# The first three stages of a two-layer language tower merged into one, with the token embedding two chunks ahead

### What does this kernel compute?

```python
def _pos_graph(seq_inputs):
    si = seq_inputs[:, :, None]
    mask = si != 0
    equal = si == si.transpose(0, 2, 1)
    tril = jnp.tril(jnp.ones((si.shape[1], si.shape[1]), dtype=jnp.float32))
    rel = equal.astype(jnp.float32) * tril
    rel = rel * mask.astype(jnp.float32) * mask.transpose(0, 2, 1).astype(jnp.float32)
    norm = rel.sum(-2, keepdims=True)
    norm = jnp.where(norm == 0, 1.0, norm)
    return rel / norm

def _get_pos_emb(seq_inputs, emb_table):
    seq_mask = seq_inputs != 0
    length = seq_mask.sum(1, keepdims=True)
    coo = jnp.arange(seq_inputs.shape[1])[None, :] * seq_mask
    pos_index = (length - coo) * seq_mask
    return emb_table[pos_index]          # table of T + 1 = 129 rows, 64 wide

A_in = _pos_graph(seq_inputs)
pe = _get_pos_emb(seq_inputs, emb_table)
nrm = jnp.sqrt(jnp.sum(pe * pe, axis=1, keepdims=True))   # over the tokens
pe = pe / jnp.maximum(nrm, EPS)
h_n = jnp.einsum('bth,oh->bto', pe, W_in)
pe = jnp.einsum('bji,bjh->bih', A_in, h_n) + b_oah
...
h = _L0_tok_ref(x, ...)
h = h + _L0_attn_ref(_layernorm(h, axis=-1), ...)
h = h + _L0_ffn_ref(_layernorm(h, axis=-1), ...)
h = h + _L1_attn_ref(_layernorm(h, axis=-1), ...)
h = h + _L1_ffn_ref(_layernorm(h, axis=-1), ...)
```

### What does the change do?

The three stages become one, `front_stage`, with one block. The tokens have a semaphore of their own, so that the index computation waits for them alone; the broadcasts of index and tokens come in two parts, the first of which holds chunks 0 and 1, and the token broadcast is issued after the index is ready. The three-part table follows when the other early loads are in. The embedding of chunk c + 2 is issued behind the projection of chunk c; even and odd sequences of a chunk are written to the two halves of the 128 output partitions (column halves of the array), so that copy, square and sum work on 128 x 256 elements and not on 64 x 512. The norm no longer divides the embedding: its inverse scales a copy of `w_in` for each sequence. ACT takes the root with its own function, in place of POOL's power; POOL compares the tokens, by an int32 subtraction, in place of DVE's exclusive or. Scaling and bias of the output are one operation for each sequence. Angles and sines, masks, phase and weight transposes are placed between the chunks, ACT copies the transposed weights and the larger products, and the weights for the products are loaded ahead of the others. The setup of the table, the helpers and some declarations are left out below.

```diff
+def front_stage(nc, S, A, L, pairs, products):
+    NP2 = CH // 2
...
+        differ = sb("differ", [128, 2, CH, T], I32)
+        graph = sb("graph", [128, 2, CH, T])
+        pe_sb = sb("pe_sb", [128, 2, NP2, T])
+        pe_sq = sb("pe_sq", [128, 2, NP2, T])
+        nrm = sb("nrm", [128, 2, NP2])
+        w_scaled = sb("w_scaled", [128, 2, NP2, D])
...
+            def prepare():
+                st = set_st
...
+                dve.wait_ge(x_in, 16)
+                dve.wait_ge(iotas_made, 1)
...
+                do(V.tensor_scalar(S.maskT[:, :], xT_i[:, :], 0.0, None, ALU.not_equal))
+                dve.wait_ge(early_in, 16 * len(early))
+                dve.wait_ge(masks_made, 1)
...
+                st.mark("table")
+                dve.wait_ge(w_turned, 1)
...
+            def mark(c):
+                r = c % 2
+                hot_st.start(dve, c)
+                tok = bass.ds(c * W, W)
+                dve.wait_ge(idx_in[0 if c < 2 else 1], 16)
+                if c >= 2:
+                    dve.wait_ge(embedded, c - 1)
+                hot_st.done(V.tensor_scalar(onehot[:, r, :], S.idx_bc[:, tok], S.iota_part[:, 0:1], None, ALU.is_equal))
+                hot_st.done(V.tensor_scalar(onehot_last[:, r, :], S.idx_bc[0:3, tok], float(T), None, ALU.is_equal))
+                hot_st.mark("one-hot")
+                hot_st.end()
+            def connect(c):
+                r = c % 2
+                graph_st.start(dve, c)
+                dve.wait_ge(compared, c + 1)
+                if c >= 2:
+                    dve.wait_ge(gathered, c - 1)
+                graph_st.done(V.scalar_tensor_tensor(graph[:, r, :, :], differ[:, r, :, :], 0.0,
+                                                     bc(S.triG[:, :].unsqueeze(1), [128, CH, T]), ALU.is_equal, ALU.mult))
+                graph_st.mark("graph")
+                graph_st.end()
+            def sum_squares(c):
+                norm_st.start(dve, c)
+                dve.wait_ge(squared, c + 1)
+                if c >= 2:
+                    dve.wait_ge(scaled, c - 1)
+                norm_st.done(V.reduce_sum(nrm[:, c % 2, :], pe_sq[:, c % 2, :, :], AX.X))
+                norm_st.mark("summed")
+            def scale(c):
+                r = c % 2
+                dve.wait_ge(rooted, c + 1)
+                norm_st.do(V.tensor_scalar(nrm[:, r, :], nrm[:, r, :], 1e-12, None, ALU.max))
+                norm_st.do(V.reciprocal(nrm[:, r, :], nrm[:, r, :]))
+                if c >= 2:
+                    dve.wait_ge(projected, c - 1)
+                V.tensor_tensor(w_scaled[:, r, :, :], bc(S.w_inT[:, :].unsqueeze(1), [128, NP2, D]),
+                                bc(nrm[:, r, :].unsqueeze(2), [128, NP2, D]), ALU.mult).then_inc(scaled, 1)
+                norm_st.end()
+            def finish(c):
+                st = fin_st
+                st.start(dve, c)
+                out = S.ps[4 + c % 2][:, 0:CH * (D + 1)].rearrange("p (k d) -> p k d", d=D + 1)
+                dve.wait_ge(gathered, c + 1)
+                st.do(V.reciprocal(wgt[:, :], out[:, :, D]))
+                st.do(V.tensor_tensor(wgt[:, :], wgt[:, :], S.maskT[:, c * CH:c * CH + CH], ALU.mult))
+                for k in range(CH):
+                    st.done(V.scalar_tensor_tensor(S.h[:, c * CH + k, :], out[:, k, 0:D], wgt[:, k:k + 1], S.b_oah[:, :],
+                                                   ALU.mult, ALU.add))
+                st.mark("taken")
+                st.wait()
+                measure_h(nc, S, st, c, stats)
+                st.mark("measured")
+                st.end()
+            prepare()
+            mark(0)
+            mark(1)
+            angles()
+            sum_squares(0)
+            connect(0)
+            scale(0)
+            for c in range(NCH):
+                if c + 2 < NCH:
+                    mark(c + 2)
+                if c > 0:
+                    finish(c - 1)
+                if c + 1 < NCH:
+                    sum_squares(c + 1)
+                    connect(c + 1)
+                    scale(c + 1)
+                if c == 0:
+                    copy_sines()
+                    masks()
+                if c == 1:
+                    copy_phases()
+                if c == NCH - 2:
+                    weigh_outputs()
+            finish(NCH - 1)
+            dve.wait_ge(stat_rooted, 1)
+            late_st.done(V.reciprocal(S.rstd[:, :], S.rstd[:, :]))
+            put_products()
+            sp.dma_start(x_row[:, :], A["x"]).then_inc(x_in, 16)
             for dst, src in early:
                 sp.dma_start(dst, src, allow_slow_non_contiguous=True).then_inc(early_in, 16)
+            set_st.after(sp, "idx")
             sp.dma_start(A["idx_scratch"], idx_bf[:, :]).then_inc(idx_out, 16)
             sp.wait_ge(idx_out, 16)
+            for k, (lo, hi) in enumerate(parts):
+                sp.dma_start(S.idx_bc[:, lo * T:hi * T].rearrange("p (b t) -> p b t", t=T),
+                             A["idx_scratch"][lo:hi, :].partition_broadcast(128)).then_inc(idx_in[k], 16)
+                sp.dma_start(S.x_bc[:, lo * T:hi * T].rearrange("p (b t) -> p b t", t=T),
+                             A["x"][lo:hi, :].partition_broadcast(128)).then_inc(xbc_in[k], 16)
+            for dst, src in products:
+                sp.dma_start(dst, src, allow_slow_non_contiguous=True).then_inc(products_in, 16)
+            for dst, src in pairs:
+                sp.dma_start(dst, src, allow_slow_non_contiguous=True).then_inc(weights_in, 16)
+            sp.wait_ge(zeros_made, 1)
+            for r in range(0, S.slots, 128 * 32):
+                sp.dma_start(A["slot_x"][r:r + 128 * 32, :].rearrange("(p n) d -> p n d", p=128),
+                             S.zeros[:, :].rearrange("p (n d) -> p n d", d=D)).then_inc(zeroed, 16)
+            sp.wait_ge(idx_in[1], 16)
+            sp.wait_ge(xbc_in[1], 16)
+            sp.wait_ge(products_in, 16 * len(products))
+            sp.wait_ge(weights_in, 16 * len(pairs))
+            sp.wait_ge(zeroed, 16 * (S.slots // 4096))
...
+            G.memset(S.zeros[:, :], 0.0).then_inc(zeros_made, 1)
+            set_st.after(pool, "columns")
+            for c in range(NCH):
+                pool.wait_ge(xbc_in[0 if c < 2 else 1], 16)
+                if c >= 2:
+                    graph_st.after(pool, "graph", c - 2)
+                G.tensor_tensor(differ[:, c % 2, :, :], S.x_bc[:, c * W:c * W + W].rearrange("p (b t) -> p b t", t=T),
+                                bc(S.xT[:, c * CH:c * CH + CH].unsqueeze(2), [128, CH, T]), ALU.subtract).then_inc(compared, 1)
...
+            def embed(c):
+                r = c % 2
                 hot_st.after(pe, "one-hot", c)
+                if c >= 2:
+                    pe.wait_ge(squared, c - 1)
                 for k in range(3):
+                    for a in range(2):
+                        M(S.ps[r][D * a:D * a + D, 0:NP2 * T].rearrange("p (j t) -> p j t", t=T), S.emb3[:, k, :],
+                          onehot[:, r, :].rearrange("p (j a t) -> p j a t", a=2, t=T)[:, :, a, :], start=(k == 0), stop=False)
+                for a in range(2):
+                    last = M(S.ps[r][D * a:D * a + D, 0:NP2 * T].rearrange("p (j t) -> p j t", t=T), S.emb_last3[:, :],
+                             onehot_last[:, r, :].rearrange("p (j a t) -> p j a t", a=2, t=T)[:, :, a, :], start=False, stop=True)
+                last.then_inc(embedded, 1)
+            def project(c):
+                r = c % 2
+                pe.wait_ge(copied, c + 1)
+                pe.wait_ge(scaled, c + 1)
+                if c > 0:
+                    pe.wait_ge(hn_copied, c)
+                for j in range(NP2):
+                    for a in range(2):
+                        rows = slice(D * a, D * a + D)
+                        last = M(S.ps[2 + a][:, D * j:D * j + D], pe_sb[rows, r, j, :], w_scaled[rows, r, j, :], start=True, stop=True)
                 last.then_inc(projected, 1)
+            def gather(c):
+                r = c % 2
+                pe.wait_ge(hn_copied, c + 1)
                 graph_st.after(pe, "graph", c)
+                if c >= 2:
                     fin_st.after(pe, "taken", c - 2)
                 for k in range(CH):
                     last = M(S.ps[4 + r][:, (D + 1) * k:(D + 1) * (k + 1)], graph[:, r, k, :], S.hn[:, r, k, :],
                              start=True, stop=True)
                 last.then_inc(gathered, 1)
...
+            def turn_weights():
+                pe.wait_ge(products_in, 16 * len(products))
+                pe.wait_ge(squared, NCH)
...
+            def multiply():
+                pe.wait_ge(wT_copied, 4)
+                late_st.after(pe, "lnbb")
...
+            nc.tensor.transpose(S.ps[6][:, 0:D], w_in[:, :, :].rearrange("p a d -> p (a d)"), idn[0:D, 0:D]).then_inc(w_turned, 1)
+            set_st.after(pe, "table")
+            embed(0)
+            embed(1)
+            for c in range(NCH):
+                project(c)
+                if c + 2 < NCH:
```

(159 more changed lines are left out.)

507 lines of the change are left out of this document (143 added, 364 removed).

### What does the profiler show before the change?

How to read it: one execution, slowest core, us unless ns; L and a number is a source line. 1 busy time by engine, 2 the same in 40 slices (tenths; PEclk the granted TensorE clock), 3 DMA queues, 4 the chain that set the end, 5 groups by cost and what they waited for, 6 DMA issues and landing times. The chain is left out here.

```text
span 754.0 us, 11878 instructions
## 1 busy us (share of the span) xinstructions
PE 492.3 (65%) x4133; PEld 351.6 (47%) x4134; DVE 505.5 (67%) x1676; ACT 234.6 (31%) x426; POOL 249.3 (33%) x327
## 2 busy tenths in 40 slices
PE   0598599500029653423779998565677768999997
PEld 0366467400027543312668783232344343777676
DVE  4688443499967858787367881376888853576666
ACT  0122132591005252100113330133444544444441
POOL 2122032175900007757445654566562000000000
PEclk9999999855559855565559998967978987999998
DMA  4035000000000096000025551011010000000000
GB/s 174 17 65 223 1 2 1 0 0 0 0 1 1 1 191 172 26 20 24 17 57 133 128 114 36 14 22 22 18 21 9 2 2 0 8 8 8 15 8 15
DMA packets 62169, 29.75 MB, mean 39 GB/s; under 512 B 48187, under 2 KB 59227, under 8 KB 61342
## 3 DMA queue, kind: packets, MB, share of 16 engines
q1 hardware_dynamic: 41118, 20.60, 10.7%
q10 hardware_dynamic: 16896, 4.20, 2.5%
q0 software_dynamic: 4096, 4.20, 2.2%
HBM read 17.44 MB, written 11.54 MB: 38 GB/s over the span
## 5 line engine op out<-in xcount | busy, mean ns | idle before, releaser
L1322 POOL DMA_INDIRECT slot_x<-xn,slot_u x64 | 63.9, 999 | 97.2 <-DVE slot_u L1263 78.3
L1778 POOL DMA_INDIRECT yg<-slot_y,slot_u x64 | 62.0, 969 | 28.7 <-issue 18.2
L2172 PE MATMUL banks<-w,hid 128*128 128x64 f32 x512 | 65.1, 281 | 0.0
L2172 PEld LDWEIGHTS banks<-w,hid 128*128 128x128 f32 x512 | 60.7, 195 | 7.2 <-issue 7.2
L2060 DVE TENSOR_TENSOR parts<-banks,share 128x512 f32<-128x512 f32 x32 | 34.4, 1074 | 36.3 <-PE banks L2172 36.3
L1035 PE MATMUL banks<-ident,qk_rows 128*128 128x128 f32 x32 | 6.1, 322 | 74.7 <-PEq L764 74.7
L1602 POOL COPY w1e<-w 64x128 f32 x128 | 39.4, 308 | 41.0 <-PE banks L1494 24.3
L2232 ACT ACTIVATE hid<-banks,b 128x512 f32<-128x512 f32 x64 | 40.3, 684 | 34.8 <-PE banks L2163 34.8
L1507 PE MATMUL banks<-w2e,hidT 128*128 128x64 f32 x256 | 35.7, 290 | 6.2 <-DVE hidT L1578 6.2
L1035 PEld LDWEIGHTS banks<-ident,qk_rows 128*128 128x128 f32 x32 | 3.9, 159 | 75.7 <-issue 75.0
L1821 PE MATMUL banks<-x3T,qkT 64*128 64x512 f32 (+1 forms) x96 | 30.4, 717 | 12.8 <-DVE h L1739 9.6
(11 more groups left out here) (384 smaller groups left out, 1257.7 us busy)
## 6 DMA issues: line engine op xcount, KB each, us to landing
slot_x<-zeros SPq DMA_DIRECT2D x4, 1024.0 KB, 7.0
w<-in_w SPq DMA_DIRECT2D x2, 2048.0 KB
xs<-slot_x SPq DMA_DIRECT2D x32, 128.0 KB, 2.4
slot_y<-ys ACTq DMA_DIRECT2D x32, 128.0 KB, 1.9
x_bc<-in_x SPq DMA_DIRECT2D x1, 2048.0 KB
idx_bc<-idx_scratch SPq DMA_DIRECT2D x1, 1024.0 KB, 4.7
slot_x<-xn,slot_u POOLq DMA_INDIRECT x64, 2.1
yg<-slot_y,slot_u POOLq DMA_INDIRECT x64, 2.5
```

Source lines behind the costliest of these rows:

```text
L1322: nc.gpsimd.indirect_dma_start(A["slot_x"], bass.IndirectOffsetOnAxis(ap=S.slot_u[:, j, b:b + 1], axis=0), S.xn[:, b, :], None).then_inc(s ...
L1778: nc.gpsimd.indirect_dma_start(yg[:, j, b, :], None, A["slot_y"], bass.IndirectOffsetOnAxis(ap=S.slot_u[:, j, b:b + 1], axis=0)).then_inc( ...
L2172: last = M(y_bank(k)[:, D * e:D * e + D], hid[:, r, e, T * k:T * k + T], S.w2_1[:, e, :], start=False, stop=(e == E1 - 1))
```

### How long did it take before?

| | us |
|---|---|
| median of three runs | 756.47 |
| lowest and highest | 752.91, 758.19 |
| the profiled execution | 755.7 |
| its span | 754.0 |

### Faster or slower?

Faster: a run takes 3.2% less time than it did.

| | before | after |
|---|---|---|
| median, us | 755.06 | 730.45 |
| lowest to highest, us | 752.91 to 758.19 | 730.33 to 733.65 |
| span of the profiled execution, us | 754.0 | 728.6 |

Each median is of four runs; those of before are the three on record and one more. The time after is 0.9681 of the time before (95% interval 0.9657 to 0.9705): 24.6 us less. The prediction had 732 us, with a range from 723 to 742.

A forecast was written before the change was run, and what follows sets the result against it. Setup, a chunk chain between DVE and PE, and a serial tail were taken to bound the first 94.04 us; first projection at 18, last gather near 62, next stage near 70 us, 24 us earlier: 756.5 - 24 = 732 us, range 723 to 742.

The forecast's parts named there:

- Setup: the first projection at 18 us, 13 us earlier: Work ahead of the first projection: it was to start at 18 us instead of 30.94 us, 13 us earlier.
- The start of the index: In setup, the tokens alone, without the other early loads, should be there at about 3 us.
- the table: In setup, the table was to be split by about 11 us.
- the angles and the first scaling: Last part of setup: angles and ACT's table loads still ahead of the first scaling, with first projection put at 18 us.
- Chunks: 5.3 us, so that the last gather ends near 62 us: The loop of chunks: 5.3 us each instead of 6.38, with the last gather ending near 62 us instead of 78.8.
- 1 us each at best: PE in a chunk: projection and embedding on two halves of the array, at best 1 us each; gather stays about 2.
- VectorE's work was to fall from about 6.0 to 4.4 us: VectorE (DVE) per chunk: loses comparison, half the sum of squares, over half the division, one output pass; 6.0 to 4.4 us.
- POOL's comparison: 1.6 us, hidden, with some of it stalling VectorE: Token comparison in the chunks: 512 elements should take POOL 1.6 us, hidden, but some of it stalls VectorE.
- Tail: 8 us from the last gather on: Last gather, near 62 us, to projection stage, near 70 us: transposes moved ahead, copies split, two block ends gone.
- The multiplications: Product multiplications in the tail, after the last gather: they took almost 5 us.
- The way to the other side: POOL's int32 comparison takes 6 us or more, blocks DVE, chunks take 9 us, total 765 us; slower had chance 0.02.
- another rhythm of the throttle: Behind 100 us, a different rhythm of throttling could take some microseconds; no chance of its own given.

### Why was the prediction right, and where its terms missed?

**The main cause.** The kernel is 24.6 us faster because its projection stage starts at 68.4 us and not at 94.0 us; what follows, 660 us, did not change. Three stretches ahead of it became shorter: setup by 9.8 us, the chunks (first projection to last gather) by 7.7 us, the tail (last gather to next stage) by 8.1 us. Four parts of this were put back one at a time, and each is the same work placed otherwise, so that it overlaps more. With the tokens made to wait for all early loads again, the next stage started 5.5 us later. With the weights of the products turned only after the last chunk, it started 3.9 us later, and the tail alone was 5.8 us longer. With the matmuls of the embedding's two column halves one half after the other, it started 3.0 us later. With the embedding one chunk ahead and not two, it started 1.9 us later (the stretch from the first projection on was 3.6 us longer, but the first projection came 1.7 us earlier). These amounts need not add up, and no single part carries the gain. Not put back were the rest of the new order in setup (4.3 us or a little more), VectorE's shorter work in a chunk, the projection on two row halves, and the block ends and split copies of the tail; what each of these brings is not shown, but for one: the comparison of tokens, moved from VectorE to POOL, brought nothing (the next stage started 0.6 us earlier with it back on VectorE).

**Setup: the first projection at 18 us, 13 us earlier.** It came at 21.14 us, 9.8 us earlier. The start of the index was right (2.54 us for about 3), and so was the table (split at 11.4 us for about 11). The term that was too small is the angles and the first scaling, which the prediction took at the length that they have alone. They ran beside POOL's comparison of tokens: two steps of the angles took 0.93 and 0.98 us and the first scaling 1.09 us, where the same operations otherwise took 0.17, 0.18 and 0.29 us. With the comparison taken off POOL the first projection came at 18.95 us. One step of the index was blocked too (1.66 us beside POOL's clearing of 2048 columns, 0.27 us otherwise), but that cost little or nothing: behind it VectorE still waited 1.0 us for the loads of the table.

**Chunks: 5.3 us, so that the last gather ends near 62 us.** A steady chunk took 5.08 us and the last gather ended at 61.3 us. Before, TensorE's sequence filled the chunk: a gather, an embedding and a projection followed one another with only 0.47 us between projection and gather, and projection to projection was 6.38 us. VectorE's own sequence was 5.84 us, so a chunk of 5 us needed both to fall. On TensorE, projection and embedding took 1.06 and 1.13 us, where the prediction had 1 us each at best. That the embedding's halves run side by side is shown: alternating, six matmuls of 256 columns took 0.85 us; one half after the other, three did. The Trainium skill, TensorEngine Tiling (Array Packing), section Key Properties, says that different tiles can load weights and multiply in parallel; by that rule, the trace of the alternating order agrees. VectorE's work was to fall from about 6.0 to 4.4 us: it fell to 4.35 us, plus 0.73 us in which it was blocked, and that sequence of 5.08 us is now the bound. With the comparisons given eight buffers, so that none ran beside a scaling in the later chunks, the chunk fell from 5.08 to 4.35 us.

**Why 61.3 came so near to 62.** In part by luck. From the first projection to the last gather the prediction had 44 us (18 to 62), and it took 40.2: 3.8 us too long there, 3.1 us too early in setup, and the two nearly cancel. The 44 us do not follow from its own chunk either: eight chunks of 5.3 us from 18 us on end at 60.4 us, and the other 1.6 us have no term.

**POOL's comparison: 1.6 us, hidden, with some of it stalling VectorE.** It took 1.04 us, and its stall was as dear as what it saved: the scaling of the weights took 1.02 us beside it and 0.29 us without it, 0.73 us lost for 0.67 us of comparison removed. With the comparison back on VectorE the chunk took 5.07 us, for 5.08. The prediction named the stall but gave it no price: it counted the 0.67 us among VectorE's savings, and the 0.9 us between its 4.4 us of work and its 5.3 us of chunk happened to be enough for the 0.73 us. The Trainium skill, SBUF — State Buffer, section Who interferes with whom, says that a VectorE instruction with two inputs from SBUF contends with a GpSimd instruction that reads SBUF, and that the one issued first blocks the other for its whole length. SBUF is the on-chip memory that holds the tiles here, and GpSimd is the engine called POOL in the rows. The rows agree: the comparison started 0.17 us before the scaling, and the scaling ended 0.15 us after it. The sum of squares, with one input, kept its 0.40 us amid the comparisons when these were given eight buffers and ran in a row.

**Tail: 8 us from the last gather on.** It took 7.1 us, where it was 15.2: the transposes ahead of the last gather and ScalarE's copies beside it let the multiplications start at 61.24 us, right behind the last gather, and not 7.5 us behind it. The multiplications still took almost 5 us.

**The way to the other side** was that POOL's comparison takes 6 us or more and makes every chunk 9 us long. It took 1.04 us, less than the 1.6 us that the prediction had worked out from 0.78 us for 256 float elements. (Chunks of 9 us would have given about 762 us by the prediction's own sum, not 765.) The fear of another rhythm of the throttle did not come true either: TensorE's mean granted clock over the execution was 0.81 before and 0.80 after, and the part behind the change kept its length.

### What carries over to other kernels?

Cut a stage's time at marks that both traces have (first projection, last gather, next stage), and price start, steady turn and tail apart; a gain of 25 us here was three gains of 8 to 10 us with different causes. When work moves from VectorE to GpSimd, ask what VectorE runs at the moment when it will start: here the release of a buffer started it just ahead of an operation with two SBUF inputs, in each of four chunks, and the move paid nothing. Freeing it from that release made the steady chunk 0.73 us shorter but brought new collisions near the start, and only 0.5 us was left of the gain; so look for operations beside which such work blocks nothing, and measure the turn.

### What did the runs show of the hardware that I had not expected?

- A VectorE operation of 128 x 5 elements, 0.17 us alone, took 0.93 us beside a GpSimd comparison of 1.04 us, and one of 32 x 128, 0.27 us alone, took 1.66 us beside a GpSimd memset of 1.80 us. Each of them ended within 0.1 us of the end of the GpSimd operation: a small operation that was blocked waited for the whole rest of the other.
- Operations with a scalar and two tensors were blocked too: three of 128 x 37 elements, 0.66 us together alone, took 2.28 us beside GpSimd's first two comparisons in the kernel that turns the product weights late.
- The start of a kernel depends on such meetings. In that same kernel, whose setup has the code of the kernel after, the second part of the tokens landed later: the third comparison started at 21.05 us and not at 19.81, the first scaling at 19.97 us took 0.29 us and not 1.09, and the first projection came 0.7 us earlier.
- The projection's eight matmul records (four products, two records each) on two row halves took 1.12 us, both when the halves alternated and when one half's two products came before the other's; on one half alone, before the change, eight took 1.97 us. For the column halves of the embedding the order did matter: 1.13 us alternating, 2.25 us in series. Why the projection overlaps in either order was not tested; its two halves also write two banks of PSUM, the memory that takes TensorE's results, where before the change all products wrote one.
- The int32 subtraction of 128 x 512 elements took GpSimd 1.04 us, less than twice the 0.78 us of a float addition of 128 x 256.
